# Squares summed two units at a time in four column tiles, two loads and two small steps reordered

## The edit

Keys' and queries' squares are summed after every second unit: four matmuls with a 128x32 indicator, one for each unit and half, each into its own 32-column tile of the bank, so that the sums lie on rows 32 apart and the maxima are taken over 128 rows. The sums' places among the projections move. In the load program the first two column blocks of transposed h come ahead of the output weights. On VectorE the diagonals of a period stand at its head instead of at the end of the one before.

```diff
-        e.wait_ge(q_sd, 16)
         e.wait_ge(q_h[0], 16 * HCN // 2)
         e.wait_ge(q_h[1], 16 * HCN // 2)
+        load_h(0)
+        load_h(1)
+        e.wait_ge(q_sd, 16)
         e.dma_start(out=wo_sb[:].rearrange("p (c n) -> p c n", c=8),
                     in_=Wo.rearrange("(c p) n -> p c n", p=128)).then_inc(q_wo, 16)
-        load_h(0)
-        load_h(1)
...
         def norms(u, bank):
-            p = u % 4
-            e.wait_ge(s_sq, u + 1)
+            pp = u % 4 // 2
+            e.wait_ge(s_sq, u + 2)
...
-            e.matmul(bank[:], ind[:, 128 * p:128 * (p + 1)], sq[u % 2][:, 0:512], start=(p == 0), stop=False)
-            e.matmul(bank[:], ind[:, 512 + 128 * p:512 + 128 * (p + 1)], sq[u % 2][:, 512:1024],
-                     start=False, stop=(p == 3)).then_inc(s_ind, 1)
+            for i in range(2):
+                for k in range(2):
+                    c = 64 * i + 32 * k
+                    mm = e.matmul(bank[c:c + 32, :], ind[:, 32 * pp:32 * (pp + 1)], sq[i][:, 512 * k:512 * (k + 1)],
+                                  start=(pp == 0), stop=(pp == 1), tile_position=(0, c), skip_group_check=True)
+                mm.then_inc(s_ind, 1)
...
             project_k(g, 0)
+            if g:
+                norms(4 * g - 2, ku)
             project_v(g, 0)
-            if g:
-                norms(4 * g - 1, ku)
...
+            if more:
+                transpose_x(g + 1, 1)
+            project_k(g, 2)
             if g:
                 e.wait_ge(s_uk, 2 * g)
             norms(4 * g, ku)
-            if more:
-                transpose_x(g + 1, 1)
-            project_k(g, 2)
-            norms(4 * g + 1, ku)
...
             project_k(g, 3)
-            norms(4 * g + 2, ku)
             project_v(g, 3)
...
                 if u == NK:
-                    norms(u - 1, ku)
-                elif u > NK:
-                    if p == 1 and s:
+                    norms(NK - 2, ku)
+                elif p == 0:
+                    norms(u - 2, qu)
+                elif p == 2:
+                    if s:
                         e.wait_ge(s_uq, 2 * s)
-                    norms(u - 1, qu)
+                    norms(u - 2, qu)
...
-                e.matmul(psS[0][:, 0:16], ones_f[0:16, :], udiag[:], start=True, stop=True).then_inc(s_bp, 1)
+                e.matmul(psS[0][:, 0:128], ones_f[:], dg[0][:], start=True, stop=True).then_inc(s_bp, 1)
...
-            e.reduce_max(uacc[:, 2:3], ku[0:16, :], axis=AXX).then_inc(s_uk, 1)
+            e.reduce_max(uacc[:, 2:3], ku[:], axis=AXX).then_inc(s_uk, 1)
...
         for j in range(NPER + 6):
+            if 9 <= j < 17:
+                diagonal(2 * j - 18)
+                diagonal(2 * j - 17)
             if j in COPY_AT:
                 unit_copy(COPY_AT[j])
...
-            if 8 <= j < 16:
-                diagonal(2 * j - 16)
-                diagonal(2 * j - 15)
             if j in (10, 12, 14, 16):
                 copy_columns((j - 10) // 2)
```

More of the change, by code:

```diff
@@ L129, in build @@
     tabq = inp("tabq", [4, 128, 4096], BF16)
-    ind_i = inp("ind", [128, 1024], BF16)
+    ind_i = inp("ind", [128, 64], BF16)
     mask_i = inp("mask", [128, 32], BF16)
@@ L151, in build @@
     epscol = sb("epscol", [128, 1])
-    ind = sb("ind_sb", [128, 1024], BF16)
+    ind = sb("ind_sb", [128, 64], BF16)
     masks = sb("masks", [128, 32], BF16)
@@ L158, in build @@
     lnbc = sb("lnbc", [128, HCN])
-    uacc = sb("uacc", [16, 4])
-    udiag = sb("udiag", [16, 16])
+    uacc = sb("uacc", [128, 4])
     bias8 = sb("bias8", [128, 8])
@@ L670, in tensor_program @@
                 if n == 1:
-                    norms(NU - 1, qu)
+                    norms(NU - 2, qu)
             if hc == 0:
                 e.wait_ge(s_bd, 2)
-                e.matmul(psS[0][:, 0:16], ones_f[0:16, :], udiag[:], start=True, stop=True).then_inc(s_bp, 1)
+                e.matmul(psS[0][:, 0:128], ones_f[:], dg[0][:], start=True, stop=True).then_inc(s_bp, 1)
             if hc:
@@ L1021, in max_q @@
             e.wait_ge(s_ind, NK + 4 * s + 4)
-            e.reduce_max(uacc[:, 3:4], qu[0:16, :], axis=AXX).then_inc(s_uq, 1)
+            e.reduce_max(uacc[:, 3:4], qu[:], axis=AXX).then_inc(s_uq, 1)
             e.wait_ge(s_uq, 2 * s + 1)
@@ L1107, in vector_program @@
         e.wait_ge(s_bd, 1)
-        e.tensor_scalar_mul(udiag[:], identb[0:16, 0:16], uacc[:, 2:3]).then_inc(s_bd, 1)
+        e.tensor_scalar_mul(dg[0][:], identb[:], uacc[:, 2:3]).then_inc(s_bd, 1)
         for hc in range(HCN):
@@ L1114, in vector_program @@
                 e.wait_ge(s_bp, 1)
-                e.reduce_max(bias8[:], psS[0][:, 0:16].rearrange("p (q h) -> p q h", h=2), axis=AXX).then_inc(s_bd, 1)
+                for k in range(2):
+                    mx = e.reduce_max(bias8[:, 4 * k:4 * k + 4].rearrange("p (a b) -> p a b", b=2),
+                                      psS[0][:, 0:128].rearrange("p (b k x) -> p k x b", b=2, k=2)[:, k, 0:4, :]
+                                      .rearrange("p (a h) b -> p a b h", h=2), axis=AXX)
+                mx.then_inc(s_bd, 1)
                 q_over(e)
@@ L1361, in prep_core @@
     perm = eo_perm()
[L1363 to L1366, removed]
+    ind = np.zeros((128, 2, 32), np.float32)
+    for pp in range(2):
+        ind[0:64, pp, 2 * pp] = 1.0
+        ind[64:128, pp, 2 * pp + 1] = 1.0
     mask = (rows[:128, None] <= 4 * np.arange(32)[None, :] + m).astype(np.float32)
@@ L1386, in prep_core @@
         "tabq": rope_tables(own_rows(m)),
-        "ind": ind.reshape(128, 1024).astype(BF),
+        "ind": ind.reshape(128, 64).astype(BF),
         "mask": mask.astype(BF),
```

## The computation

```python
xn = layernorm(x)
Q, K, V = xn @ Wq + bq, xn @ Wk + bk, xn @ Wv + bv     # 16 heads of 64
Q, K = rope_pair(Q, K)
s = softmax(causal(Q K^T) / 8) V @ Wo + bo
h = layernorm(gelu(xn @ ternary(W_fc).T)) * ln_w + ln_b   # 4096 wide
g = silu(h @ ternary(W_proj).T)
y = x + s * g
```

## Baseline

| what | value |
|---|---|
| median of 3 runs | 2065.36 us (2060.51 to 2149.93) |
| profiled execution, its time | 2063.44 us |
| its span, slowest core (core 0) | 2061.9 us |
| spans of the cores | 2044.2 to 2061.9 us |
| busy: TensorE, ScalarE, VectorE | 1922.2, 1527.9, 1043.6 us |
| exponentials (L942), x1056 | 1070.8 us busy |
| keys and values, 360 to 550 us | TensorE busy 189.16 of 190 us |
| keys and values, 60 to 300 us | TensorE busy 225.43 of 240 us |
| queries, 550 to 645 us | TensorE busy 84.68 of 95 us |
| first feed-forward product, 645 to 885 us | TensorE busy 238.86 of 240 us |
| attention, 1200 to 1500 us | ScalarE busy 294.31 of 300 us |
| start of attention, 900 to 960 us | ScalarE busy 25.48 of 60 us |

### Profiler output for the unedited kernel

How to read it: one execution, slowest core, us unless ns; L and a number is a source line. 1 busy time by engine, 2 the same in 40 slices (tenths; PEclk the granted TensorE clock), 3 DMA queues, 4 the chain that set the end, 5 groups by cost and what they waited for, 6 DMA issues and landing times.

```text
span 2061.9 us, 45607 instructions; the slowest of 8 cores (2044.2 to 2061.9 us)
## 1 busy us (share of the span) xinstructions
PE 1922.2 (93%) x16068; PEld 733.7 (36%) x16068; DVE 1043.6 (51%) x2068; ACT 1527.9 (74%) x1768; POOL 120.3 (6%) x178
## 2 busy tenths in 40 slices
PE   3999999999989999958999999999999999999995
PEld 1444444444433444423333333323332333232232
DVE  3565656657477888814666652443333332322225
ACT  1545555555524555566999999999999999999993
POOL 1101010110000000010000000000000000000000
PEclk8999999999999999978999999999999999999998
DMA  9898777776534666661434433433324433343221
GB/s 228 219 256 224 218 220 239 242 230 215 168 124 131 205 197 206 201 144 59 108 94 114 114 105 92 119 113 104 105 87 122 113 98 94 110 113 104 72 84 62
DMA packets 153635, 301.63 MB, mean 146 GB/s; under 512 B 16452, under 2 KB 69700, under 8 KB 150856
## 3 DMA queue, kind: packets, MB, share of 16 engines
q1 hardware_dynamic: 123208, 205.91, 34.2%
q0 software_dynamic: 30208, 92.81, 16.8%
HBM read 248.32 MB, written 58.74 MB: 149 GB/s over the span
## 4 chain that ended last, share of the span: by engine, by line
PE 60%; ACT 15%; DMA 9%; issue 7%; DVE 6%; ACTq 0%; DVEq 0%; POOL 0%; SPq 0%; POOLq 0%
ACT Pb L942 13%; PE psS L699 11%; PE pb L667 11%; PE pb L722 9%; PE pb L769 9%; DMA gt<-WfT 6%; PE pb L582 5%; PE psS L554 4%; PE pb L735 4%; PE pb L751 2%; DMA hcol<-h_dram 1%; DVE bst L965 1%; PE psS L570 1%; ACT kab L845 1%; DVE pa L991 1%
## 5 line engine op out<-in xcount | busy, mean ns | idle before, releaser
L942 ACT ACTIVATE Pb<-psS,bias 128x1024 bf16<-128x1024 f32 (+1 forms) x1056 | 1070.8, 1115 | 55.6 <-PE psS L701 53.4
L699 PE MATMUL psS<-Q_sb,Kr 64*128 64x512 bf16 (+11 forms) x1280 | 404.8, 344 | 32.8 <-ACT Pb L942 30.0
L701 PE MATMUL psS<-Q_sb,Kr 64*128 64x512 bf16 (+11 forms) x1280 | 407.9, 347 | 0.0
L722 PE MATMUL pb<-Pb,Vr 128*32 128x512 bf16 (+12 forms) x5120 | 328.3, 346 | 1.8 <-DVE ua L1165 1.7
L769 PE MATMUL pb<-Tp,hcol 128*128 128x512 fp8e4 x1024 | 301.9, 386 | 10.8 <-DMA hcol<-h_dram 10.8
L699 PEld LDWEIGHTS psS<-Q_sb,Kr 64*128 64x128 bf16 x1280 | 103.5, 93 | 450.9 <-issue 450.7
L582 PE MATMUL pb<-Wv_sb,xnT 128*128 128x512 bf16 x1024 | 235.2, 383 | 17.6 <-DMA Wv_sb<-Wv 17.6
L1275 DVE TENSOR_TENSOR Pb<-Pb,masks 128x128 bf16<-128x128 bf16 (+1 forms) x288 | 60.2, 215 | 354.7 <-ACT Pb L942 352.3
L554 PE MATMUL psS<-xnT,Wk_sb 128*128 128x512 bf16 x1024 | 231.4, 379 | 3.8 <-ACT kab L845 2.3
L667 PE MATMUL pb<-xoT,wft 128*128 128x512 bf16 x1024 | 226.3, 379 | 0.1
L735 PE MATMUL pb<-Pb,ones_b 128*32 128x512 bf16 (+13 forms) x2560 | 209.8, 341 | 0.0
(11 more groups left out here) (123 smaller groups left out, 1735.4 us busy)
## 6 DMA issues: line engine op xcount, KB each, us to landing
Kr<-K_dram SPq DMA_DIRECT2D x160, 256.0 KB, 3.0
Vr<-V_dram SPq DMA_DIRECT2D x160, 256.0 KB, 3.7
xt<-x_kv SPq DMA_DIRECT2D x64, 512.0 KB, 6.8
tab<-tabk SPq DMA_DIRECT2D x16, 1024.0 KB, 7.7
gt<-WfT POOLq DMA_DIRECT2D x32, 512.0 KB, 9.1
K_dram<-kr SPq DMA_DIRECT2D x64, 256.0 KB, 4.5
V_dram<-Vst SPq DMA_DIRECT2D x32, 512.0 KB, 7.8
gt<-WpT POOLq DMA_DIRECT2D x32, 512.0 KB, 6.8
```

What stands on the lines that cost most here:

```text
L699: e.matmul(b[:, off:off + width], Kr[0:64, k0:k0 + 128], Q_sb[0:64, qc + q0:qc + q0 + width], start=True, stop=True, skip_group_check=True)
L701: mm = e.matmul(b[:, 512 + off:512 + off + width], Kr[64:128, k0:k0 + 128], Q_sb[64:128, qc + q0:qc + q0 + width], start=True, stop=True, ...
L722: e.matmul(cv[c:c + 32, q0:q0 + width], Vr[:, v0_ + c:v0_ + c + 32], P[:, 512 * h + off:512 * h + off + width], start=first, stop=last, ti ...
L942: e.activation(out=Pb[n % NP][:].rearrange("p (h t) -> p h t", h=2)[:, :, 0:w], in_=psS[n % 2][:].rearrange("p (h t) -> p h t", h=2)[:, :, ...
```

## Forecast, written ahead of the run

TensorE was taken to bound up to the end of the first feed-forward product, ScalarE's exponentials attention if TensorE feeds them. Terms 12 + 7 + 11 = 30 us off 2065 gave 2035 us, 8 times in 10 between 2018 and 2050.

## On the chip

Change in run time: -1.0%.

| | before | after |
|---|---|---|
| median of 4 runs | 2064.41 us | 2041.36 us (2037.04 to 2043.2) |
| ratio, 95% interval | | 0.9897 [0.9878, 0.9916] |
| profiled execution, its time | 2063.44 us | 2040.25 us |
| span of the slowest core | 2061.9 us (core 0) | 2038.7 us (core 3) |
| busy: TensorE, ScalarE, VectorE | 1922.2, 1527.9, 1043.6 us | 1907.0, 1526.1, 1043.8 us |

The kernel became about 1% faster, 21 us by the ratio.

What follows compares the result with a forecast made beforehand.

Steps and rivals of the forecast that it cites:

- the term for h: Start of attention: transposed h loaded before the output weights removes TensorE's 10.8 us wait, all on the path.
- the two terms for the sums: Squares summed in pairs by tile matmuls: 12 us off the keys and 7 us off the queries.
- Diagonals of a period moved to its head: VectorE in attention: diagonals only trade places with the column copies, gaining nothing.
- A pair of sums: TensorE, keys and queries: a pair of units should cost about 0.32 us instead of 0.86, saving 0.54.
- Keys: 32 key pairs: 17 us if all on the path, counted as 12 for waits in roughly the first nine groups.
- Queries: 8 query pairs: 4 us from the sums, plus 3 us from fewer waits.
- the waits: Queries: 10.3 us of waits for the maximum and squares shrink by 3 us as half the stopping points go.
- The way to slower: Key groups: pair sum waits for the previous group's late square, up to 3.45 us by fifteen groups, 52 us: 2087 us.

## Afterwards

### Why the prediction was right and where its sums were off

The kernel became 1% faster, from 2064.41 to 2041.36 us; the forecast was 2035, within 2%, with a range of 2018 to 2050. The gain has two causes of about equal size. Putting the loads of the first two blocks of transposed h ahead of the output weights, with nothing else changed, brought the kernel to 2050.2 and 2052.0 us and attention from 1176.3 to 1165.8. Summing the squares in pairs in column tiles, with the loads and diagonals left as they were, brought it to 2052.09 us, ratio 0.9949. The forecast counted 30 us and the gain was 21: the term for h held, while the two terms for the sums, 19 us together, came out at about 10, and only the width of the range covered that.

- **h loaded first, 11 us forecast: 10.5 measured with the loads alone, 11.4 in the whole change.** The mechanism was the one forecast: on core 0 h landed at most 13.7 us after its issue instead of 30.3, TensorE's wait for it went on every core, and ScalarE, whose exponentials bound attention, no longer starved behind it (busy 39.19 instead of 25.48 of 60 us near its start). That the size fits so closely is partly luck. The 10.8 us came from the one core whose page was read; over the eight cores the wait before was 6.6 to 12.4 us, median 9.3. And the gain is not the wait alone: with the new sums but the old loads the wait was 6.8 us in the median, yet the stage was 10.9 us longer than with h first. The granted clock after the pause, 0.64 against 0.85 in the stretch that answers to it, would fit the rest, but no run took the clock apart from the wait.
- **Diagonals of a period moved to its head, nothing forecast: nothing measured.** With only the loads exchanged, attention was within 0.9 us of the whole change.
- **A pair of sums, saving 0.54 us forecast: 0.43 measured.** The price of four tile matmuls was read from one start to the next, 0.32 us, in a place where the matmuls ahead of them were tiles too. Behind a full-width projection among the keys the entry costs 0.1 us more, which shows as a projection of 3.55 instead of 3.46 us. Behind a wait it did not show: among the queries the tiles took 0.33 us in all.
- **Keys, 12 us forecast: 6.3 measured** (5.5 to 7.8, over the four kernels that differ in the sums and the loads). Besides the smaller saving, the step that failed is where the saving is lost. The forecast lost it to loads in the first nine groups and took the later ones as bound by TensorE alone, since TensorE was 189 of 190 us busy there. In fact most cores reach their steady 31.4 us by the fifth group; a longer row of slow groups was a trait of core 0, which happened to be profiled as the slowest. And in every steady group one of the two pairs lies beside VectorE's chain of rotation, statistics, rotation, maximum and normalisation, which was already 0.23 us longer than TensorE's work beside it. So the later groups were not bound by TensorE alone: a group went from 31.37 to 30.95 us, one pair's worth, and a wait of 0.5 us for normalised x now ends every steady group. Moving the maximum, 0.85 us, out of the chain showed it: the group fell to 30.29 us and the kernel to 2030.39 us. The same move before the change brought 31.14 from 31.37, so with the maximum out of the way the sums were worth both pairs, 0.85 us a group.
- **Queries, 7 us forecast (4 of sums, 3 of waits): 3.6 measured in the median, 2.7 like for like.** On four cores before and on two after, one projection ran at a lower granted clock and took 1.7 us longer, which shifts the median; the cores without it went from 74.2 to 71.5 us. The same projection on core 0 and on core 1 before, where the granted clock was 0.76 and 1.00 in the 7 us around it:

```profile
623.11 5.30 PE L570 MATMUL psS<-xoT,Wq_sb 128*128 128x512 bf16 x16
618.29 3.62 PE L570 MATMUL psS<-xoT,Wq_sb 128*128 128x512 bf16 x16
```

The sums gave their 4 us (16 units at 0.43 before; eight pairs after, seven of them at 0.33 behind a wait). The step that failed is the waits: they did not shrink by 3 us but grew by 1.6, from 10.3 us (4.8 for squares, 5.5 for the maximum) to 10.3 for squares and 1.6 for a copy. Half the stopping points did not mean half the waiting. Of the two sums before, one mostly found its square ready; the one stop that is left carries the whole lag. A pair of query units after, on core 0, in TensorE's timeline:

```profile
552.31 0.40 PE L596 MATMUL pb<-sq,ind_sb 128*32 128x512 bf16 x4 [1.32 <-DVE sq L1006]
552.64 3.63 PE L569 MATMUL pb<-xoT,Wq_sb 128*128 128x512 bf16 x16
556.11 3.62 PE L569 MATMUL psS<-xoT,Wq_sb 128*128 128x512 bf16 x16
561.03 0.40 PE L596 MATMUL pb<-sq,ind_sb 128*32 128x512 bf16 x4 [1.31 <-DVE sq L1006]
```

Copy, rotation and square of the first unit outlast the projection of the second by 1.3 us here, and by up to 2.1 us at the seven stops.

- **The way to slower, a stall for the previous group's square at every key group, did not come.** All seven waits for squares lie among the queries; in the keys there is none.

### What to carry to other kernels

An engine that is 99% busy can still be paced by a second engine's chain, here by 0.23 us a group: before a saving there is counted, follow that chain back and see how much slack it has at each meeting point, for the smallest slack caps the gain. Where such a chain carries work that nobody waits for, like a running maximum, put that work behind what the busy engine needs. At a change of stage, order the loads by when they are first read: here one exchange of lines was worth as much as restructured matmuls.

### What the runs showed of the hardware

- Four 128x32 tile matmuls of 512 columns behind a full-width run cost 0.43 us, against 0.86 for four full-width ones: half, not a quarter. About 0.1 us of that is the entry and 0.33 the tiles to the next start; behind a wait of TensorE only the 0.33 showed.
- Two loads of 1 MB each landed within 30.3 us behind a 2 MB load whose issue began 2.1 us earlier on the same engine, and within 13.7 us ahead of it (core 0); the 2 MB then took 27.5 instead of 24.0 us, which nobody waited for.
- The pause for h went with a lower granted clock behind it. After the old one, in which TensorE was busy for 8.43 of 20 us, the next 20 us were granted 0.64 of the clock though TensorE worked for 15.52 of them; with h in time the same stretch had 0.85. How much of the stage's gain that is was not measured.
- In a stretch of 7 us that was granted 0.76 of the clock one projection of 16 matmuls among the queries took 5.30 us, and 3.62 in one granted 1.00. Four of eight cores had such a slow projection before and two after; that is 0.9 of the 3.6 us by which the queries' median fell.
